# Staging the cast value weight through a DRAM scratch tensor at the end of phase 1

**Profile.** One profiled execution on the slowest core, in us unless ns is written; L12 is line 12 of the kernel. 1 busy time (PEld: TensorE's weight loads), 2 busy tenths in 40 slices (PEclk: granted clock), 3 DMA queues, 4 the chain that ended last, 5 costly groups with the idle time before them and its releaser, 6 DMA issues.

```text
span 5014.0 us, 38824 instructions; the slowest of 8 cores (4996.1 to 5014.0 us)
## 1 busy us (share of the span) xinstructions
PE 2896.9 (58%) x12406; PEld 1210.2 (24%) x12406; DVE 2104.6 (42%) x3029; ACT 704.7 (14%) x1051; POOL 84.0 (2%) x162
## 2 busy tenths in 40 slices
PE   2000002589999999999999983324443444443444
PEld 1000000134444444444444431111111111111111
DVE  0677687311111222222221123446556565556665
ACT  0000000111111111111111110011111111111111
POOL 1000000000000000000000000000000000000000
PEclk8555555789999999999999996656676676766667
DMA  4897865221111111111111012410000000000000
GB/s 94 235 249 240 242 235 170 84 61 34 34 34 36 35 35 36 35 36 34 36 35 35 24 30 78 134 51 9 17 9 9 9 9 9 17 9 9 9 9 9
DMA packets 245574, 315.06 MB, mean 63 GB/s; under 512 B 164448, under 2 KB 164480, under 8 KB 241280
## 3 DMA queue, kind: packets, MB, share of 16 engines
q10 hardware_dynamic: 47232, 134.24, 8.8%
q1 hardware_dynamic: 179072, 96.50, 8.2%
q0 software_dynamic: 19072, 81.83, 5.6%
HBM read 213.95 MB, written 67.12 MB: 56 GB/s over the span
## 4 chain that ended last, share of the span: by engine, by line
PE 49%; DVE 30%; issue 9%; DMA 8%; ACT 4%; DVEq 1%; ACTq 0%; SPq 0%; POOL 0%; POOLq 0%
PE ps_s L672 17%; PE ps_z L686 9%; PE ps_z L728 9%; PE ps_h L1011 4%; PE ps_l L693 2%; DVE f1k L919 2%; DVE f1k L932 2%; DVE f1k L936 2%; DVE f1k L943 2%; DVE f1k L940 2%; DVE ln_scr L542 2%; PE ps_o L1080 2%; DVE ln_scr L539 2%; ACT f1k L923 2%; DMA w2q_scr<-wq_out 1%
## 5 line engine op out<-in xcount | busy, mean ns | idle before, releaser
L672 PE MATMUL ps_s<-q_fm,k_buf 128*128 128x512 bf16 x4096 | 897.0, 380 | 28.3 <-DMA k_buf<-xn_scr 28.3
L708 DVE TENSOR_TENSOR z_acc<-ps_z,z_acc 128x512 f32<-128x512 f32 x240 | 165.9, 691 | 1149.9 <-PE ps_z L686 1148.5
L678 ACT ACTIVATE p_sb<-ps_s,c_nshift 128x512 bf16<-128x512 f32 x512 | 351.7, 687 | 1608.5 <-PE ps_s L672 1608.5
L672 PEld LDWEIGHTS ps_s<-q_fm,k_buf 128*128 128x128 bf16 x4096 | 400.8, 98 | 514.0 <-issue 32.1
L686 PE MATMUL ps_z<-v_buf,p_sb 128*128 128x512 bf16 x2048 | 454.6, 380 | 74.9 <-ACT p_sb L678 70.6
L728 PE MATMUL ps_z<-v_buf,p_sb 128*128 128x512 bf16 x2048 | 453.1, 379 | 0.0
L1080 PE MATMUL ps_o<-w2q_sb,hq_fm 128*128 128x512 bf16 x1024 | 360.7, 530 | 65.8 <-DVE hq_fm L1070 65.8
L1065 PE MATMUL ps_t<-ident,hq_bf 128*128 128x128 bf16 x512 | 64.3, 305 | 539.1 <-DVE hq_bf L1058 539.1
L1011 PE MATMUL ps_h<-w1q_sb,xq_fm 128*128 128x512 bf16 x1024 | 272.9, 415 | 64.7 <-ACT h_sb L1024 63.5
L420 PE MATMUL ps_k<-ones_f32col,asums 128*1 128x1 f32 x2 | 0.2, 164 | 507.5 <-DVE asums L415 507.5
L686 PEld LDWEIGHTS ps_z<-v_buf,p_sb 128*128 128x128 bf16 x2048 | 196.1, 98 | 333.3 <-issue 107.6
(11 more groups left out here) (126 smaller groups left out, 2515.8 us busy)
## 6 DMA issues: line engine op xcount, KB each, us to landing
x_tile<-x_in ACTq DMA_DIRECT2D x128, 512.0 KB, 4.8
wq_stream<-w1t POOLq DMA_DIRECT2D x16, 2048.0 KB, 11.4
xn_scr<-xn_tm ACTq DMA_DIRECT2D x128, 256.0 KB, 5.0
wq_stream<-w2t POOLq DMA_DIRECT2D x64, 512.0 KB, 4.9
v_buf<-xn_scr SPq DMA_DIRECT2D x128, 256.0 KB, 2.6
w1q_scr<-wq_out ACTq DMA_DIRECT2D x8, 1024.0 KB, 10.4
w2q_scr<-wq_out ACTq DMA_DIRECT2D x32, 256.0 KB, 3.5
xr_tile<-x_in ACTq DMA_DIRECT2D x16, 512.0 KB, 4.2
```

The source lines that it names most:

```text
L672: eng.matmul(ps_s[sp][:], k_buf[par][:, dc, kt * P:(kt + 1) * P], q_fm[:, dc, qg * QG:(qg + 1) * QG], start=(dc == 0), stop=(dc == DC - 1)))
L678: pl.op("scalar", lambda eng, kt=kt, sp=sp: eng.activation(out=p_sb[:, kt, :], in_=ps_s[sp][:], func=AF.Exp, scale=1.0 / 32.0, bias=c_nshi ...
L708: eng.tensor_add(out=z_acc[:, t, 0:512], in0=ps_z[qt][:], in1=z_acc[:, t, 0:512]),
```

**Old kernel.**

| what | value |
|---|---|
| time, median of 3 runs | 5027.94 us (5022.68 to 5204.38) |
| the profiled execution: time, span | 5015.62 us, 5014.0 us |
| spans of the eight cores | 4996.1 to 5014.0 us |
| TensorE busy | 2896.9 us (58% of the span) |
| VectorE busy | 2104.6 us (42%) |
| ScalarE busy | 704.7 us (14%) |
| granted TensorE clock, mean of the slowest core | 0.787 |

**Reference program.**

```python
x = x + layernorm(attn(layernorm(x), Wq, bq, Wk, bk, Wv, bv))
x = x + layernorm(ffn(layernorm(x), W1, b1, W2, b2))
# attn
q, k, v = x @ Wq.T + bq, x @ Wk.T + bk, x @ Wv.T + bv
z = softmax(q @ k.T / 32) @ v
# ffn: ternary weights, 8-bit activations
h = gelu(bitlinear(x, W1, b1)); y = bitlinear(h, W2, b2)
```

**Patch.** The f32 value weight wvt is read once more at the end of phase 1: eight GpSimd DMAs cast it to bf16 into the eight chunks of the folded matrix, and eight DMAs on ScalarE's queue store them to a new DRAM tensor, wv_scr. In the last key group wv_ep is loaded from wv_scr in bf16 on SyncE's queue, where it was loaded from wvt with a cast on GpSimd's. The gate of that load is the same.

```diff
     xn_scr = nc.dram_tensor("xn_scr", [NT_ALL, P, E], BF16, kind="Internal").ap()
+    wv_scr = nc.dram_tensor("wv_scr", [EC, P, E], BF16, kind="Internal").ap()
...
                 emit_wquant_b(2)
+        for ec in range(EC):
+            pl.op("gpsimd", lambda eng, ec=ec: eng.dma_start(
+                out=m_chunks[ec][:], in_=wvt[ec * P:(ec + 1) * P, :]),
+                reads=[bt(m_name(ec))], writes=[bt(m_name(ec))], dma="LD_G")
+            pl.op("scalar", lambda eng, ec=ec: eng.dma_start(
+                out=wv_scr[ec], in_=m_chunks[ec][:]),
+                reads=[bt(m_name(ec))], writes=[bt("wv_scr")], dma="LD_A")
         emit_wquant_b(100)
...
                 for ec in range(EC):
-                    pl.op("gpsimd", lambda eng, ec=ec: eng.dma_start(
-                        out=wv_ep[:, ec, :], in_=wvt[ec * P:(ec + 1) * P, :]),
-                        writes=[bt("wv_ep")], dma="LD_G", extra=wv_gate)
+                    pl.op("sync", lambda eng, ec=ec: eng.dma_start(
+                        out=wv_ep[:, ec, :], in_=wv_scr[ec]),
+                        reads=[bt("wv_scr")], writes=[bt("wv_ep")],
+                        dma="LD_S", extra=wv_gate)
```

**Outcome.** Run time went up by 0.51%.

| what | before | after |
|---|---|---|
| time, median of 12 runs each | 5022.61 us (5009.74 to 5408.23) | 5043.71 us (5035.5 to 5273.32) |
| the profiled execution: time, span | 5015.62 us, 5014.0 us | 5037.37 us, 5035.8 us |
| spans of the eight cores, mean | 5004.2 us | 5026.7 us |
| granted TensorE clock, mean of the slowest core | 0.787 | 0.786 |

The ratio is 1.0051, with a 95% interval of 1.0033 to 1.0069: slower by half a per cent, 25.6 us of 5022.61.

What follows compares the result with a forecast made beforehand. TensorE was taken to bound the kernel where work is removed (0 us gained), the uncovered round trip where it is added: 4 + 8 x 2.8 = 26, less 2, is 24 us; 5028 + 24 = 5052 us, range 5032 to 5072.

Steps and rivals of the forecast that it cites:

- the shorter load of wv_ep gains nothing: Last key group: wv_ep lands some 158 us before its first reader, so a shorter castless load from another queue gains 0 us.
- the whole round trip: End of phase 1: new loads and stores lie wholly between last projection group and key loads, adding 24 us, never regained.
- The sum: Phase boundary: 4 + 8 x 2.8 = 26 us, less 2 us until the old barrier, 24 us added.
- The term of the stores: Phase boundary: eight stores to one tracked buffer, each waiting for the one before, 8 x 2.8 us.
- The first load: Phase boundary: the first casting load into the chunks lands 3.8 us after its issue, counted as 4 us.
- The guard against a longer wait: Phase boundary: if casting loads crowd the stores, up to the 34 us of eight loads taken one after another.
- The counter-argument: Phase boundary: stores and loads overlap almost fully, some 8 us of one load and store show, run differences swallow them; 5030 us.

**Why the prediction was right.**

The main cause of the measured slowdown is the wait for the staging at the end of phase 1. Eight casting loads and eight stores stand between the last projection matmul and a barrier of all engines and DMA queues, and the key loads of the attention start only behind it. From the last copy into q_fm, the projected queries, to the first transposed key load it was 1.5 to 1.6 us before and 27.7 to 30.4 us after, on the eight cores; with the same staging moved into the projection the wait was 1.2 us.

- That the shorter load of wv_ep gains nothing was right. The weight was in place some 158 us before its first reader, and is now 171 us before it. With the staging kept and the load put back on GpSimd's queue with its cast, the kernel was slower by the same amount: ratio 1.0054, interval 1.0028 to 1.0079, against 1.0051 for the whole change.
- That the whole round trip lies on the path that sets the end, and that nothing gives it back, was right. From the last copy into q_fm to the first matmul that reads wv_ep the mean of the cores grew from 2078.8 to 2105.2 us, by 26.4, about as much as the wait, which grew by 27.0; with the staging done earlier the stretch was 2076.9.
- The sum, 4 us for a first load and 8 x 2.8 for the stores, less 2, made 24 us. The wait grew by 27.0, the ratio of 1.0051 makes 25.6 of 5022.61, and the medians of 12 runs differ by 21.1. Part of what the sum missed are the first issue and the steps between transfers: on the slowest core they are 1.5 of the 30.8 us from the last matmuls to the first key load. The 5052 us that were predicted lie above the measured 5043.71 mainly because the sum was put on the first median of 5028, which over more runs became 5022.61.
- The term of the stores came out near by luck: it was mis-sized in two ways that nearly cancel. The 2.8 us for each store were those of a load of the same 256 KB. A store that waits for another of its kind takes 2.0; but the first two, which run beside casting loads still in flight, take 6.5 to 7.6 and 3.1 to 5.3 on the eight cores. The eight together are 22.3 to 24.2 us where the sum had 22.4. The first load, put at 4 us, took 3.6 to 5.1, with seven others issued behind it.
- The guard against a longer wait, loads landing one after another in 34 us, was not needed: without stores the eight loads took 15.2 us from first issue to last landing on the slowest core. They write eight different buffers, so none waits for another, and all were issued within 4 us.
- The counter-argument, that loads and stores overlap almost fully and only 8 us of one load and one store show, was sized wrongly. With every store freed from the others the wait was still 19.6 to 22.5 us, and with no store at all 14.1 to 17.5. The time of one load and one store says little where eight loads keep the DMA engines 95% busy.

Two limits thus lie close together. The loads without the stores make a wait of 14.1 to 17.5 us, the stores without the loads 17.3 to 18.0; run beside each other they slow each other, and in the change the six last stores come after the loads, one at a time. In the changed kernel's busy times by window, on its slowest core, the first stretch is the one in which loads are in flight, the second the one of stores alone:

```profile
989.00:1004.00 15.00, 0.00 (x0) 0.00 (x0) 0.00 (x0) 0.00 (x0) 3.07 (x6) 0.56 0.97 169
1005.00:1017.00 12.00, 0.00 (x0) 0.00 (x0) 0.00 (x0) 0.00 (x0) 0.00 (x0) 0.50 0.32 124
```

The columns are the window in us, its length, the busy us of PE, PEld, DVE, ACT and POOL, the granted clock, the DMA share and GB/s. First the DMA engines are nearly always busy (0.97); then they are mostly idle (0.32) while each store waits for the one before it.

That loads from GpSimd's queue and stores from ScalarE's share the DMA engines is also what the Trainium skill states, in "DMA: Bandwidth & Descriptors", section "Issuing engines are not separate DMA queues": DMAs run on the same 16 engines and interleave, whichever engine started them. The traces agree: where every store was freed from the others, so that stores run beside the loads, the longest casting load took 12.3 to 15.4 us on the eight cores (14.4 on the slowest), and 8.9 to 12.4 (11.3) with the stores left out.

What stays open is the exact time of the kernel with the staging moved earlier. Its ratio, 1.0024 (0.9984 to 1.0064), leaves room for a small cost, and its trace shows one: the projection, with the staging in it, took 184.4 us from its first copy into q_fm to its last, against 180.4 before. Why it took those 4 us longer is not shown.

**What to carry to other kernels.**

Before a load is made shorter, look how long its data lie ready ahead of the first reader: with 158 us of slack the gain is nothing, and any preparation that it needs is paid in full. A staging through memory belongs where buffers are free and other work runs on beside it, not between the last work of a phase and its barrier; ending it more than 30 us before the boundary took the wait from 28 us to 1, and made the projection some 4 us longer. A dependence tracker that knows a scratch tensor as one buffer makes its slices wait for one another; but track them apart only after looking at the DMA share, since here it took the wait no lower than about 21 us.

**What the runs showed of the hardware.**

- Eight casting loads (512 KB of f32 each, 256 KB written) took 15.2 us together at the end of phase 1, with the DMA engines 95% busy, and in the kernel before about 33.7 us in the last key group, where each had to wait for the one before it (2878.4 to 2908.3 us, and 3.8 to land).
- Stores of 256 KB that wait for one another take 2.0 us each with 0.07 between them, and leave the DMA engines 0.32 busy. The Trainium skill, "DMA: Bandwidth & Descriptors", section on the anatomy of one DMA, has about 2.0 us of each transfer fixed, plus bytes / 436e3. By that fit, which the page gives for GpSimd's path, 262,144 bytes would take an estimated 2.6 us; the stores from ScalarE's queue measured 2.0, so the fit is too large for them.
- The first store, issued while casting loads are in flight, took 6.5 to 7.6 us on the eight cores of the changed kernel, more than three times the 2.0 to 2.1 us that it took with the loads left out.
